# Keys and context mix as single float32 products in a gated cross-attention and expert kernel

## The chip, the cores and the metric

The kernel runs on one core of a Trainium2 chip. The metric is the device time of one execution in microseconds (us), as the median of several runs. The profile shows one more execution, taken by the hardware profiler.

## The reference, cut to what matters

A block of two residual parts over 32 batches of 100 tokens with 512 channels. The first part is cross-attention with 16 heads of 128 channels onto 361 context rows of 256 channels; the second is a layer of 32 experts, of which each token takes 4. The change touches two products of the first part only.

```python
q = (hidden_states @ Wq).reshape(B, Sq, H, D)
k = (encoder_hidden_states @ Wk).reshape(B, Skv, H, D)
v = (encoder_hidden_states @ Wv).reshape(B, Skv, H, D)
q = rmsnorm(q, gq)
k = rmsnorm(k, gk)
scores = jnp.einsum('bqhd,bkhd->bhqk', q, k) * scale
attn = jax.nn.softmax(scores, axis=-1)
out = jnp.einsum('bhqk,bkhd->bqhd', attn, v)
...
return out @ Wo
```

The kernel does not form v. It mixes the context rows with the probabilities first (attn times context) and multiplies the mix by Wv after that, which gives the same values. The two products that the change is about are the keys (context times Wk) and this mix.

## The kernel before

**Units.** The attention part is cut into 128 units: 16 pairs of batches, and in each pair 2 batches times 4 groups of 4 heads, so 8 units (`l` is 0 to 7) per pair. Each engine runs its own program of `steps(s, l)`, once for the first pair, in a hardware loop (`Fori`) for the 14 pairs in between, once for the last pair, and then six steps more that empty the pipeline. Semaphores alone tie the engines together. The order on each engine is written out by hand.

**One step on TensorE (PE)** works on four units at once. For the newest unit it makes the raw keys (`raw_keys`, L1157): for each of three tiles of context rows (t) and two halves of the context channels (c) a product with 512 columns into `ps_k`, so six products per unit. Between them it transposes the keys of the unit before (`transpose_keys`), and at i = 1, 3 and 5 it does short pieces of other work, such as the transposes of the next batch's context (`transpose_ctx`, L1089). Then comes the mix of the unit three steps back (`mix_context`, L1230): for two halves of the channels (c) and three tiles of context rows (t) a product with 400 columns, so six products again. Then the transposes of probabilities (`transpose_probs`), the scores of the unit before in two pieces (`scores(0)`, `scores(1)`, L1226), the product with Wv (L1298), in four of the eight steps the queries (L1111), and in two of the eight steps the product with Wo (L1284).

**Three products for one.** Each raw-key product and each mix product is made of three float32r matmuls of halves. An operand `a` is kept as `hi`, which is `a` rounded to float32r, and `lo`, which is `a - hi`, also in float32r. The sum is hi\*lo + hi\*hi + lo\*hi. All other matmuls of the attention part take plain float32 operands (the transposes as well).

**Who makes the halves.** VectorE (DVE) splits Wk once, ahead of the first unit (L865, L867). It splits the transposed context as it takes it out of PSUM (`drain_ctxT`, L836 and L838), two chunks per batch. It splits the transposed probabilities of each unit: `pT_hi` at L937 and `pT_lo` at L957, both in its step after ScalarE (ACT) has moved them from PSUM to `pT_whole` (`drain_probs`, L731). GpSimd (POOL) splits the context rows of each batch (`split_ctx`, L556). The `whole` tensors lie on the same memory as the `lo` tensors, which overwrite them.

**Around it.** DVE's step holds, in this order: short drains, the sum of squares of the raw keys (L915), the maxima of scores(0), the normalised keys `kn` (L926), `pT_hi`, the residual and its statistics (at l = 3 and 7), the copy to `oT` (L950), the maxima of scores(1), `pT_lo`, and the normalised rows `xn2` (at l = 3 and 7). PE starts a new unit's keys only when `kn` of the unit before is there (`kn_ready`), since both use `ps_k`. It starts the mix behind `pT_split` and `ctx_split`.

After the attention part come the routing of tokens to experts and 132 expert tiles, on which the change has no part.

Of the kernel before, what the change touches and what calls it, by code (L numbers as in the profile page):

```python
# [6 lines left out]
fp32 = mybir.dt.float32  # L7
f32r = mybir.dt.float32r
bf16 = mybir.dt.bfloat16
i32 = mybir.dt.int32  # L10
# [41 lines left out]
def flamingo_block(nc, x, ctx, g_xattn, g_ffn, wq, wk, wv, wo, gq, gk,  # L52
# [29 lines left out]
    with ctxstack as outer:  # L82
        def sem(name):
            return outer.enter_context(nc.semaphore(name))
# [23 lines left out]
        def sb(name, shape, dt=fp32):  # L108
            return attn.enter_context(nc.sbuf_tensor(name, shape, dt))
# [4 lines left out]
        whole = ExitStack()  # L114
        wk_whole = whole.enter_context(nc.sbuf_tensor("wk_whole", [128, CC, H * D], fp32))
        ctx_whole = whole.enter_context(nc.sbuf_tensor("ctx_whole", [128, 2, KT, DC], fp32))
        pT_whole = whole.enter_context(nc.sbuf_tensor("pT_whole", [128, KT, GH * SQ], fp32))
        whole.close()
        wk_lo = sb("wk_lo", [128, CC, H * D], f32r)
        ctx_lo = sb("ctx_lo", [128, 2, KT, DC], f32r)  # L120
        pT_lo = sb("pT_lo", [128, KT, GH * SQ], f32r)
        ctx_hi = sb("ctx_hi", [128, 2, KT, DC], f32r)
        pT_hi = sb("pT_hi", [128, KT, GH * SQ], f32r)
        wk_hi = sb("wk_hi", [128, CC, H * D], f32r)
# [15 lines left out]
        ctxT_hi = sb("ctxT_hi", [128, 2, CC, KT * 128], f32r)  # L140
        ctxT_lo = sb("ctxT_lo", [128, 2, CC, KT * 128], f32r)
# [141 lines left out]
        wk_split = sem("wk_split")  # L283
        ctxT_rounded = sem("ctxT_rounded")
        ctx_split = sem("ctx_split")
        pT_rounded = sem("pT_rounded")
        pT_split = sem("pT_split")
# [92 lines left out]
        parts = [(slice(0, 128), slice(0, KT - 1)), (slice(0, KROWS[-1]), slice(KT - 1, KT))]  # L380
        probs_use = {}
# [20 lines left out]
        def ctx_rows_in(eng, batch, slot):  # L402
            full = SK // 128
            src = rows(ctx, batch)
            eng.dma_start(ctx_whole[:, slot, 0:full, :],
                          src[0:full * 128, :].rearrange("(t p) c -> p t c", p=128)).then_inc(ctx_loaded[slot], 16)
            eng.dma_start(ctx_whole[0:KROWS[-1], slot, full, :], src[full * 128:SK, :]).then_inc(ctx_loaded[slot], 16)
# [23 lines left out]
        def _(sp):  # L431
# [10 lines left out]
            sp.dma_start(wk_whole[:], wk.rearrange("(c p) n -> p c n", p=128)).then_inc(wk_loaded, 16)  # L442
# [81 lines left out]
        def _(pool):  # L524
# [10 lines left out]
            pool.memset(ctxT_hi[:, :, :, SK:].bitcast(i32), 0).then_inc(consts_ready, 1)  # L535
            pool.memset(ctxT_lo[:, :, :, SK:].bitcast(i32), 0).then_inc(consts_ready, 1)
            pool.wait_ge(consts_ready, 6)
# [17 lines left out]

            def split_ctx(slot, batch):  # L556

                pool.wait_ge(ctxT_rounded, CC * (batch + 1))
                pool.sem_inc(pool_turns, 1)
                for rows_, ts in parts:  # L560
                    pool.tensor_copy(ctx_hi[rows_, slot, ts, :], ctx_whole[rows_, slot, ts, :]).then_inc(ctx_split, 1)
                pool.wait_ge(ctx_split, 4 * batch + 2)
                pool.sem_inc(pool_turns, 1)
                for rows_, ts in parts:
                    pool.tensor_tensor(ctx_lo[rows_, slot, ts, :], ctx_whole[rows_, slot, ts, :],
                                       ctx_hi[rows_, slot, ts, :].bitcast(fp32), ALU.subtract).then_inc(ctx_split, 1)
# [5 lines left out]
            def steps(s, l):  # L572
# [33 lines left out]
                for at, rel in ((1, 0), (5, 1)):  # L606
                    if l == at and s.cur:
                        split_ctx(rel, 2 * p + rel)
# [88 lines left out]
        def _(act):  # L697
# [29 lines left out]
            def steps(s, l):  # L727
                p = s.pair
                n = UNITS * p + l
                def drain_probs(t):  # L730
                    drain(pT_whole[0:KROWS[t], t, :], lambda bank: bank[0:KROWS[t], 0:GH * SQ], GH * SQ)  # L731
# [31 lines left out]
                if s.unit(l - 2):  # L763
                    for t in range(KT):
                        drain_probs(t)
                    probs_use[s.place, l] = uses.count
# [43 lines left out]
        def _(dve):  # L810
# [22 lines left out]
            def drain_ctxT(slot, batch):  # L833
                for c in range(CC):
                    next_full()
                    dve.tensor_copy(ctxT_hi[:, slot, c, 0:SK], ps_dve[:, 0:SK]).then_inc(ctxT_rounded, 1)  # L836
                    dve.wait_ge(ctxT_rounded, CC * batch + c + 1)
                    dve.tensor_tensor(ctxT_lo[:, slot, c, 0:SK], ps_dve[:, 0:SK],  # L838
                                      ctxT_hi[:, slot, c, 0:SK].bitcast(fp32), ALU.subtract).then_inc(dve_drained, 1)
# [24 lines left out]
            dve.wait_ge(wk_loaded, 16)  # L864
            dve.tensor_copy(wk_hi[:], wk_whole[:]).then_inc(wk_split, 1)  # L865
            dve.wait_ge(wk_split, 1)
            dve.tensor_tensor(wk_lo[:], wk_whole[:], wk_hi[:].bitcast(fp32), ALU.subtract).then_inc(wk_split, 1)  # L867
            drain_query_sums(0)

            def steps(s, l):  # L870
# [62 lines left out]
                if s.unit(l - 2):  # L933
                    use = probs_use[s.place, l]
                    dve.wait_ge(act_drained, use + (p - 1) * ACT_USES if s.place == "loop" else use)
                    for rows_, ts in parts:
                        dve.tensor_copy(pT_hi[rows_, ts, :], pT_whole[rows_, ts, :]).then_inc(pT_rounded, 1)  # L937
# [16 lines left out]
                if s.unit(l - 2):  # L954
                    dve.wait_ge(pT_rounded, 2 * (n - 2) + 2)
                    for rows_, ts in parts:
                        dve.tensor_tensor(pT_lo[rows_, ts, :], pT_whole[rows_, ts, :],  # L957
                                          pT_hi[rows_, ts, :].bitcast(fp32), ALU.subtract).then_inc(pT_split, 1)
# [112 lines left out]
        def _(pe):  # L1071
# [17 lines left out]
            def transpose_ctx(slot, batch_of_slot, c):  # L1089
                pe.wait_ge(ctx_loaded[slot], 32 * (batch_of_slot + 1))  # L1090
                bank = dve_use()
                for t in range(KT):
                    rows_ = KROWS[t]
                    last = transpose(bank[:, 128 * t:128 * t + rows_],
                                     ctx_whole[0:rows_, slot, t, 128 * c:128 * c + 128], rows_)
                last.then_inc(dve_full, 1)
# [28 lines left out]
            pe.wait_ge(consts_ready, 7)  # L1125
# [17 lines left out]
            pe.wait_ge(wk_split, 2)  # L1143
            def steps(s, l):
# [6 lines left out]
                kT_uses, mix_uses = [], []  # L1151

# [252 lines left out]
```

## Time and profile before

| what | us |
|---|---|
| median of 3 timed runs | 3918.69 |
| lowest and highest of them | 3913.45, 3927.09 |
| span of the profiled execution | 3922.0 |
| the same, from the first keys to the last (39 to 2790) | 2751 |
| PE busy over the whole span | 3761.0 |
| DVE, ACT, POOL busy over the whole span | 1676.2, 1435.5, 1606.6 |

Busy time is the time in which at least one instruction of the engine runs. The records of matmuls overlap: a matmul's duration is the time from its start to its last result, and the next one starts before that. What a matmul costs the engine is therefore the distance from its start to the start of the next, not its duration. A float32 matmul of the program appears as two records.

### The profile page before, as it was taken

Reading aid. Unit: us, or ns where it says so; the run is one execution under the profiler, and the core shown is the slowest. Engines: PE = TensorE matmul, PEld = TensorE weight load, DVE = VectorE, ACT = ScalarE, POOL = GpSimd, SP = SyncE. Lnnn points to the kernel's source line nnn. Section 1 sums busy time; section 2 is a strip of 40 time slices with the busy share of each in tenths; the row PEclk is TensorE's granted clock in tenths of the full one; section 3 lists DMA queues with packets and bytes.
Section 4 is the critical chain, followed back from the end, with each engine's and each line's share of the span. In section 5 each row is a group of like instructions: output and inputs, shape, how many; then the busy total and the mean of one; then the engine's idle time right before and its main releaser. Section 6 shows DMA issues by size and latency. Waiting matters only on the chain.

```text
span 3922.0 us, 58031 instructions
## 1 busy us (share of the span) xinstructions
PE 3761.0 (96%) x18456; PEld 2670.6 (68%) x18457; DVE 1676.2 (43%) x2983; ACT 1435.5 (37%) x3094; POOL 1606.6 (41%) x1655
## 2 busy tenths in 40 slices
PE   7999999999999999999999999999948999999998
PEld 6778787777778787777778787777735444444443
DVE  3454535444454535444454535444475222222222
ACT  2444444433444444433444434334301222222222
POOL 3443434433343534433343434433332444444444
PEclk9999999999999999999999999999968999999999
DMA  4000000000000000000000000000022455665331
GB/s 150 11 15 16 11 15 14 15 13 13 21 11 15 14 12 14 15 13 15 19 11 15 14 12 14 15 13 15 5 78 71 106 134 139 176 151 136 74 75 32
DMA packets 103188, 167.78 MB, mean 43 GB/s; under 512 B 12513, under 2 KB 56911, under 8 KB 102499
## 3 DMA queue, kind: packets, MB, share of 16 engines
q0 software_dynamic: 29936, 63.53, 8.2%
q1 hardware_dynamic: 73075, 101.50, 8.1%
q8 instruction: 159, 2.61, 0.3%
q14 instruction: 18, 0.15, 0.0%
HBM read 125.02 MB, written 48.32 MB: 44 GB/s over the span
## 4 chain that ended last, share of the span: by engine, by line
PE 87%; DVE 5%; DMA 3%; issue 2%; ACT 2%; POOL 1%; SPq 0%; POOLq 0%; DVEq 0%; ACTq 0%
PE ps_k L1161 13%; PE ps_dve L1284 11%; PE ps_act L1235 11%; PE ps_s L1351 11%; PE ps_act L1111 9%; PE ps_act L1087 8%; PE ps_s L1226 8%; PE ps_dve L1298 4%; PE ps_k L1373 3%; PE ps_dve L1373 3%; PE ps_dve L1120 2%; DMA out<-o_tile,scatter_now 2%; PE ps_dve L1320 1%; PE ps_dve L1087 1%; PE ps_s L1349 1%
## 5 line engine op out<-in xcount | busy, mean ns | idle before, releaser
L709 ACT ACTIVATE kT<-ps_act 128x361 f32<-128x361 f32 x512 | 241.3, 473 | 690.2 <-PE ps_act L1087 690.2
L1351 PE MATMUL ps_s<-w_ring,xT_tile 128*128 x1056 | 490.3, 607 | 0.0
L577 POOL TENSOR_TENSOR p_inv<-p_sum,minus_one 100x2 f32<-100x2 f32 x256 | 198.2, 774 | 700.8 <-ACT probs L744 699.2
L1284 PE MATMUL ps_dve<-wo_sb,oT 128*100 128x512 f32 x1024 | 444.8, 592 | 0.7 <-DVE oT L950 0.7
L877 DVE TENSOR_REDUCE s_max<-ps_s 100x2 f32<-100x722 f32 x256 | 231.9, 906 | 435.1 <-PE ps_s L1226 435.1
L1161 PE MATMUL ps_k<-wk_lo,ctxT_hi 128*128 128x512 f32 x768 | 375.9, 490 | 21.4 <-DVE oT L950 15.0
L670 POOL DMA_INDIRECT out<-o_tile,scatter_now x132 | 210.5, 1595 | 411.6 <-issue 277.0
L581 POOL TENSOR_TENSOR probs<-probs,p_inv 100x722 f32<-100x722 f32 x256 | 367.2, 1435 | 20.1
L1226 PE MATMUL ps_s<-kT,qT 128*100 128x361 f32 x1024 | 357.5, 471 | 10.3 <-ACT probs L744 5.9
L1111 PE MATMUL ps_act<-xT,wq_sb 128*128 128x200 f32 x2048 | 362.9, 336 | 0.7 <-DVE xT L843 0.7
L915 DVE TENSOR_REDUCE k_ss<-kn 128x12 f32<-128x1536 f32 x128 | 224.4, 1753 | 321.6 <-ACT kn L758 320.6
L1111 PEld LDWEIGHTS ps_act<-xT,wq_sb 128*128 128x128 f32 x2048 | 350.1, 192 | 8.8 <-issue 7.5
L1351 PEld LDWEIGHTS ps_s<-w_ring,xT_tile 128*128 128x128 f32 x1056 | 190.5, 190 | 220.7 <-issue 220.7
L1284 PEld LDWEIGHTS ps_dve<-wo_sb,oT 128*100 128x100 f32 x1024 | 168.4, 167 | 252.6 <-issue 251.8
L744 ACT ACTIVATE probs<-ps_s,s_bias,rq 100x361 f32<-100x361 f32 x512 | 329.0, 649 | 8.7 <-DVE s_bias L879 8.7
L1057 DVE TENSOR_SCALAR g_min<-ps_s 128x256 f32<-128x256 f32 x132 | 56.0, 424 | 592.2 <-PE ps_s L1351 592.2
L1161 PE MATMUL ps_k<-wk_hi,ctxT_lo 128*128 128x512 f32 x768 | 306.6, 399 | 0.0
L1161 PE MATMUL ps_k<-wk_hi,ctxT_hi 128*128 128x512 f32 x768 | 304.6, 397 | 0.0
L592 POOL TENSOR_TENSOR rk<-k_se,minus_half 128x12 f32<-128x12 f32 x128 | 294.0, 2297 | 10.6
L1235 PE MATMUL ps_act<-pT_lo,ctx_hi 128*128 128x400 f32 (+1 forms) x768 | 267.6, 348 | 4.3 <-DVE pT_lo L957 4.0
L1235 PE MATMUL ps_act<-pT_hi,ctx_lo 128*128 128x400 f32 (+1 forms) x768 | 265.5, 346 | 0.0
L1235 PE MATMUL ps_act<-pT_hi,ctx_hi 128*128 128x400 f32 (+1 forms) x768 | 264.8, 345 | 0.0
(185 smaller groups left out, 6371.3 us busy)
## 6 DMA issues: line engine op xcount, KB each, us to landing
w_ring<-in_L_ffn_w_gate SPq DMA_DIRECT2D x32, 512.0 KB, 3.9
w_ring<-in_L_ffn_w_up SPq DMA_DIRECT2D x32, 512.0 KB, 5.1
w_ring<-in_L_ffn_w_down SPq DMA_DIRECT2D x32, 512.0 KB, 6.6
ctx_whole<-in_ctx SPq DMA_DIRECT2D x32, 256.0 KB, 2.7
x_in<-in_x SPq DMA_DIRECT2D x32, 200.0 KB
x<-in_x SPq DMA_DIRECT2D x32, 200.0 KB
out<-x SPq DMA_DIRECT2D x32, 200.0 KB
xn_rows<-xn SPq DMA_DIRECT2D x32, 200.0 KB
```

Source lines behind the costliest of these rows:

```text
L581: pool.tensor_tensor(pr, pr, p_inv[:, 2 * hp:2 * hp + 2].unsqueeze(2) .broadcast_to([SQ, 2, SK]), ALU.mult).then_inc(probs_ready, 1)
L592: pool.tensor_tensor(rk[:].rearrange("p t h -> p (t h)"), k_se[:].rearrange("p t h -> p (t h)"), minus_half[:, 0:KT * GH], ALU.pow).then_i ...
L709: act.activation(dst, src(bank), ACT.Copy, **({} if scale is None else {"scale": scale}))\
L744: act.activation(probs[:, h, :], ps_s[0:SQ, j, 0:SK], ACT.Exp, bias=s_bias[:, hp, j:j + 1], scale=rq[:, g, h, r:r + 1], accum_out=p_sum[:, ...
L1087: return nc.tensor.transpose(dst, src, ident[0:size, 0:size])
L1111: last = mm(bank[:, 2 * SQ * j:2 * SQ * (j + 1)], wq_sb[:, c, D * h:D * h + D], xT[:, c, :, :].rearrange("p r q -> p (r q)"), start=(c == ...
L1161: last = mm(ps_k[:, t, :], rows_part[:, slot, c, 128 * t:128 * t + 128], weights_part[:, c, GH * D * g:GH * D * (g + 1)], start=(c == 0 an ...
L1226: last = mm(ps_s[0:SQ, j, 0:SK], qT[:, GH * mid_g + h, mid_slot, :], kT[:, h, :], start=True, stop=True)
L1235: last = mm(bank[:, 0:GH * SQ], rows_part[0:KROWS[t], old_slot, t, 128 * c:128 * c + 128], probs_part[0:KROWS[t], t, :], start=(t == 0 and ...
L1284: last = mm(bank[0:SQ, :], oT[:, h, :], wo_sb[:, h, :], start=(h == 0), stop=(h == H - 1))
L1351: last = mm(ps_gu[:, r, :], xT_tile[:, r, c, :], wr[:, ds(w + c * 2 * F, 2 * F)], start=False, stop=(c == MC - 1))
L1373: last = mm(ps_o[1 - r][:], hidT[:, 1 - r, c, :], wr[:, ds(wb + MC * 2 * F + c * DM, DM)], start=False, stop=(c == FC - 1))
```

## The change

Each product of the keys and each product of the mix becomes one float32 matmul in place of three float32r matmuls. The `hi` and `lo` tensors and all instructions that make them are taken out, on DVE and on POOL, with their five semaphores. ScalarE's drain, the loads of the context and of Wk write straight to what the matmuls read. The order of work on each engine is otherwise the same. Ahead of the mix PE waits for the ScalarE drain of the probabilities in place of `pT_split` and `ctx_split`, and ahead of the first unit for the load of Wk in place of `wk_split`.

```diff
-        wk_lo = sb("wk_lo", [128, CC, H * D], f32r)
-        ctx_lo = sb("ctx_lo", [128, 2, KT, DC], f32r)
-        pT_lo = sb("pT_lo", [128, KT, GH * SQ], f32r)
-        ctx_hi = sb("ctx_hi", [128, 2, KT, DC], f32r)
-        pT_hi = sb("pT_hi", [128, KT, GH * SQ], f32r)
-        wk_hi = sb("wk_hi", [128, CC, H * D], f32r)
+        wk_sb = sb("wk_sb", [128, CC, H * D])
+        ctx_sb = sb("ctx_sb", [128, 2, KT, DC])
+        pT = sb("pT", [128, KT, GH * SQ])
...
-            def split_ctx(slot, batch):
-
-                pool.wait_ge(ctxT_rounded, CC * (batch + 1))
-                pool.sem_inc(pool_turns, 1)
-                for rows_, ts in parts:
-                    pool.tensor_copy(ctx_hi[rows_, slot, ts, :], ctx_whole[rows_, slot, ts, :]).then_inc(ctx_split, 1)
-                pool.wait_ge(ctx_split, 4 * batch + 2)
-                pool.sem_inc(pool_turns, 1)
-                for rows_, ts in parts:
-                    pool.tensor_tensor(ctx_lo[rows_, slot, ts, :], ctx_whole[rows_, slot, ts, :],
-                                       ctx_hi[rows_, slot, ts, :].bitcast(fp32), ALU.subtract).then_inc(ctx_split, 1)
...
-                    dve.tensor_copy(ctxT_hi[:, slot, c, 0:SK], ps_dve[:, 0:SK]).then_inc(ctxT_rounded, 1)
-                    dve.wait_ge(ctxT_rounded, CC * batch + c + 1)
-                    dve.tensor_tensor(ctxT_lo[:, slot, c, 0:SK], ps_dve[:, 0:SK],
-                                      ctxT_hi[:, slot, c, 0:SK].bitcast(fp32), ALU.subtract).then_inc(dve_drained, 1)
+                    dve.tensor_copy(ctxT[:, slot, c, 0:SK], ps_dve[:, 0:SK]).then_inc(dve_drained, 1)
...
-            dve.wait_ge(wk_loaded, 16)
-            dve.tensor_copy(wk_hi[:], wk_whole[:]).then_inc(wk_split, 1)
-            dve.wait_ge(wk_split, 1)
-            dve.tensor_tensor(wk_lo[:], wk_whole[:], wk_hi[:].bitcast(fp32), ALU.subtract).then_inc(wk_split, 1)
...
-                if s.unit(l - 2):
-                    use = probs_use[s.place, l]
-                    dve.wait_ge(act_drained, use + (p - 1) * ACT_USES if s.place == "loop" else use)
-                    for rows_, ts in parts:
-                        dve.tensor_copy(pT_hi[rows_, ts, :], pT_whole[rows_, ts, :]).then_inc(pT_rounded, 1)
...
-                if s.unit(l - 2):
-                    dve.wait_ge(pT_rounded, 2 * (n - 2) + 2)
-                    for rows_, ts in parts:
-                        dve.tensor_tensor(pT_lo[rows_, ts, :], pT_whole[rows_, ts, :],
-                                          pT_hi[rows_, ts, :].bitcast(fp32), ALU.subtract).then_inc(pT_split, 1)
...
-            pe.wait_ge(wk_split, 2)
+            pe.wait_ge(wk_loaded, 16)
...
-                    for rows_part, weights_part in ((ctxT_hi, wk_lo), (ctxT_hi, wk_hi), (ctxT_lo, wk_hi)):
-                        last = mm(ps_k[:, t, :], rows_part[:, slot, c, 128 * t:128 * t + 128],
-                                  weights_part[:, c, GH * D * g:GH * D * (g + 1)],
-                                  start=(c == 0 and weights_part is wk_lo),
-                                  stop=(c == CC - 1 and rows_part is ctxT_lo))
+                    last = mm(ps_k[:, t, :], ctxT[:, slot, c, 128 * t:128 * t + 128],
+                              wk_sb[:, c, GH * D * g:GH * D * (g + 1)], start=(c == 0), stop=(c == CC - 1))
...
-                        for rows_part, probs_part in ((ctx_hi, pT_lo), (ctx_hi, pT_hi), (ctx_lo, pT_hi)):
-                            last = mm(bank[:, 0:GH * SQ],
-                                      rows_part[0:KROWS[t], old_slot, t, 128 * c:128 * c + 128],
-                                      probs_part[0:KROWS[t], t, :], start=(t == 0 and probs_part is pT_lo),
-                                      stop=(t == KT - 1 and rows_part is ctx_lo))
+                        last = mm(bank[:, 0:GH * SQ], ctx_sb[0:KROWS[t], old_slot, t, 128 * c:128 * c + 128],
+                                  pT[0:KROWS[t], t, :], start=(t == 0), stop=(t == KT - 1))
...
-                    pe.wait_ge(pT_split, 2 * (n - 3) + 2)
-                    pe.wait_ge(ctx_split, 4 * (2 * p + (l - 3) // NG) + 4)
+                    pe.wait_ge(act_drained, acts.at(probs_use))
```

## Rows read from the trace of the kernel before

**Rows 1.** The page: the span, and busy time, share and instructions of each engine.

```profile
span 3922.0 us, 58031 instructions
...
PE 3761.0 (96%) x18456; PEld 2670.6 (68%) x18457; DVE 1676.2 (43%) x2983; ACT 1435.5 (37%) x3094; POOL 1606.6 (41%) x1655
```

**Rows 2.** The page: the chain that ended last, share of the span by engine.

```profile
PE 87%; DVE 5%; DMA 3%; issue 2%; ACT 2%; POOL 1%; SPq 0%; POOLq 0%; DVEq 0%; ACTq 0%
```

**Rows 3.** Stages: stretch, length, busy time (count) per engine, granted clock, DMA share, GB/s.

```profile
39.00:2790.00 2751.00, 2709.94 (x15197) 2165.05 (x15196) 1314.11 (x2083) 1154.79 (x2520) 1133.85 (x1070) 1.00 0.05 15
```

**Rows 4.** Groups by line, forms apart, PE: count | busy us, mean ns | idle before.

```profile
L1161 PE MATMUL ps_k<-wk_lo,ctxT_hi 128*128 128x512 f32 x768 | 375.9, 490 | 21.4 <-DVE oT L950 15.0 <-issue 3.4 <-DVE kn L926 2.9
```

**Rows 5.** Timeline of PE in one unit: start us, us, engine, line, names, count.

```profile
1537.39 0.48 PE L1161 MATMUL ps_k<-wk_lo,ctxT_hi 128*128 128x512 f32 x1
1537.71 0.39 PE L1161 MATMUL ps_k<-wk_hi,ctxT_hi 128*128 128x512 f32 x1
1537.94 0.40 PE L1161 MATMUL ps_k<-wk_hi,ctxT_lo 128*128 128x512 f32 x1
1538.18 0.47 PE L1087 MATMUL ps_act<-ident,kn 128*128 128x128 f32 x3
...
1541.28 0.40 PE L1161 MATMUL ps_k<-wk_lo,ctxT_hi 128*128 128x512 f32 x1
...
1541.98 0.35 PE L1235 MATMUL ps_act<-pT_lo,ctx_hi 128*128 128x400 f32 x1
...
1545.27 0.51 PE L1087 MATMUL ps_act<-ident,probs 100*128 100x100 f32 x4
```

**Rows 6.** Timeline of PE: float32 work of 361, 512 and 200 columns, after transposes.

```profile
1531.16 1.38 PE L1226 MATMUL ps_s<-kT,qT 128*100 128x361 f32 x4
1532.38 0.88 PE L1087 MATMUL ps_act<-ident,probs 100*128 100x100 f32 x8
...
1569.14 13.90 PE L1284 MATMUL ps_dve<-wo_sb,oT 128*100 128x512 f32 x32
1582.88 5.58 PE L1111 MATMUL ps_act<-xT,wq_sb 128*128 128x200 f32 x32
```

**Rows 7.** What PE waited for: us in total, times, longest.

```profile
PE ps_k L1161 <- DVE oT L950: 15.0, 11, 1.6
...
PE ps_dve L1087 <- DVE ctxT_lo L838: 8.8, 15, 1.3
PE ps_dve L1087 <- DVE xn L830: 7.9, 3, 3.6
...
PE ps_act L1235 <- DVE pT_lo L957: 4.0, 2, 2.0
```

**Rows 8.** Timeline, all engines: load for scores(1), a drain of probabilities, keys at l = 0.

```profile
1519.66 0.86 PEld L1226 LDWEIGHTS ps_s<-kT,qT 128*100 128x100 f32 x4 [0.27 <-ACT probs L744]
...
1532.92 0.90 ACT L709 ACTIVATE pT_whole<-ps_act 128x400 f32<-128x400 f32 x2 [1.01 <-PE ps_act L1087]
...
1593.01 0.49 PE L1161 MATMUL ps_k<-wk_lo,ctxT_hi 128*128 128x512 f32 x1 [1.58 <-DVE oT L950]
```

**Rows 9.** Groups by line, DVE and POOL: count | busy us, mean ns | idle before.

```profile
L957 DVE TENSOR_TENSOR pT_lo<-pT_whole,pT_hi 128x800 fp32r<-128x800 f32 (+1 forms) x256 | 191.4, 788 | 0.0
L937 DVE CAST pT_hi<-pT_whole 128x800 fp32r<-128x800 f32 (+1 forms) x256 | 126.0, 534 | 3.6 <-ACT pT_whole L709 3.5
...
L838 DVE TENSOR_TENSOR ctxT_lo<-ps_dve,ctxT_hi 128x361 fp32r<-128x361 f32 x64 | 34.3, 536 | 2.2
...
L565 POOL TENSOR_TENSOR ctx_lo<-ctx_whole,ctx_hi 128x512 fp32r<-128x512 f32 x64 | 64.6, 1032 | 5.8 <-POOL ctx_hi L561 5.8
```

**Rows 10.** Timeline of PE where the pipeline empties, with idle time and its releaser.

```profile
2812.06 0.56 PE L1087 MATMUL ps_dve<-ident,xn 100*128 100x100 f32 x4 [2.90 <-DVE xn L830]
...
2825.46 0.46 PE L1235 MATMUL ps_act<-pT_lo,ctx_hi 128*128 128x400 f32 x1 [1.93 <-DVE pT_lo L957]
```

**Rows 11.** Timeline of PE ahead of the first unit.

```profile
29.40 2.80 PE L1120 MATMUL ps_dve<-ones_col,q_sq 128*100 128x1 f32 x16 [1.29 <-DVE ctxT_lo L838]
```

More of the change, by code:

```diff
@@ L7 @@
 fp32 = mybir.dt.float32
-f32r = mybir.dt.float32r
 bf16 = mybir.dt.bfloat16
@@ L111, in flamingo_block @@
         wq_sb = sb("wq_sb", [128, MC, H * D])
[L114 to L118, printed above, removed]
-        wk_lo = sb("wk_lo", [128, CC, H * D], f32r)
-        ctx_lo = sb("ctx_lo", [128, 2, KT, DC], f32r)
-        pT_lo = sb("pT_lo", [128, KT, GH * SQ], f32r)
-        ctx_hi = sb("ctx_hi", [128, 2, KT, DC], f32r)
-        pT_hi = sb("pT_hi", [128, KT, GH * SQ], f32r)
-        wk_hi = sb("wk_hi", [128, CC, H * D], f32r)
+        wk_sb = sb("wk_sb", [128, CC, H * D])
+        ctx_sb = sb("ctx_sb", [128, 2, KT, DC])
+        pT = sb("pT", [128, KT, GH * SQ])
         wv_sb = sb("wv_sb", [128, CC, H * D])
@@ L139, in flamingo_block @@
         ln_rstd = sb("ln_rstd", [SQ, 2, 2, 1])
-        ctxT_hi = sb("ctxT_hi", [128, 2, CC, KT * 128], f32r)
-        ctxT_lo = sb("ctxT_lo", [128, 2, CC, KT * 128], f32r)
+        ctxT = sb("ctxT", [128, 2, CC, KT * 128])
         qT = sb("qT", [128, H, 2, SQ])
@@ L282, in flamingo_block @@
         wk_loaded, wq_loaded, wv_loaded, wo_loaded = (sem(f"w{c}_loaded") for c in "kqvo")
[L283 to L287, printed above, removed]
         wq0_loaded = sem("wq0_loaded")
@@ L377, in batch @@
                 return self.prev if r < 0 else (self.cur if r < 2 else self.nxt)
-        parts = [(slice(0, 128), slice(0, KT - 1)), (slice(0, KROWS[-1]), slice(KT - 1, KT))]
-        probs_use = {}
         def run(eng, steps, uses=()):
@@ L404, in ctx_rows_in @@
             src = rows(ctx, batch)
-            eng.dma_start(ctx_whole[:, slot, 0:full, :],
+            eng.dma_start(ctx_sb[:, slot, 0:full, :],
                           src[0:full * 128, :].rearrange("(t p) c -> p t c", p=128)).then_inc(ctx_loaded[slot], 16)
-            eng.dma_start(ctx_whole[0:KROWS[-1], slot, full, :], src[full * 128:SK, :]).then_inc(ctx_loaded[slot], 16)
+            eng.dma_start(ctx_sb[0:KROWS[-1], slot, full, :], src[full * 128:SK, :]).then_inc(ctx_loaded[slot], 16)
         def attention_stored(eng):
@@ L441, in _ @@
             sp.dma_start(wq_sb[:, :, 0:GH * D], wq_rows[:, :, 0:GH * D]).then_inc(wq0_loaded, 16)
-            sp.dma_start(wk_whole[:], wk.rearrange("(c p) n -> p c n", p=128)).then_inc(wk_loaded, 16)
+            sp.dma_start(wk_sb[:], wk.rearrange("(c p) n -> p c n", p=128)).then_inc(wk_loaded, 16)
             sp.wait_ge(wk_loaded, 16)
@@ L534, in _ @@
             pool.memset(ones_col[:], 1.0).then_inc(consts_ready, 1)
-            pool.memset(ctxT_hi[:, :, :, SK:].bitcast(i32), 0).then_inc(consts_ready, 1)
-            pool.memset(ctxT_lo[:, :, :, SK:].bitcast(i32), 0).then_inc(consts_ready, 1)
-            pool.wait_ge(consts_ready, 6)
+            pool.memset(ctxT[:, :, :, SK:], 0.0).then_inc(consts_ready, 1)
+            pool.wait_ge(consts_ready, 5)
             pool.affine_select(out=ident[:], in_=ident[:], compare_op=ALU.not_equal, fill=1.0, base=0,
@@ L605, in steps @@
                         norm_root(1, 2 * p + rel, rel % 2)
-                for at, rel in ((1, 0), (5, 1)):
-                    if l == at and s.cur:
-                        split_ctx(rel, 2 * p + rel)
             run(pool, steps)
@@ L730, in drain_probs @@
                 def drain_probs(t):
-                    drain(pT_whole[0:KROWS[t], t, :], lambda bank: bank[0:KROWS[t], 0:GH * SQ], GH * SQ)
+                    drain(pT[0:KROWS[t], t, :], lambda bank: bank[0:KROWS[t], 0:GH * SQ], GH * SQ)
                 def drain_keys(h):
@@ L765, in steps @@
                         drain_probs(t)
-                    probs_use[s.place, l] = uses.count
                 if s.unit(l - 1):
@@ L1094, in transpose_ctx @@
                     last = transpose(bank[:, 128 * t:128 * t + rows_],
-                                     ctx_whole[0:rows_, slot, t, 128 * c:128 * c + 128], rows_)
+                                     ctx_sb[0:rows_, slot, t, 128 * c:128 * c + 128], rows_)
                 last.then_inc(dve_full, 1)
@@ L1124, in _ @@
             query_uses = []
-            pe.wait_ge(consts_ready, 7)
+            pe.wait_ge(consts_ready, 6)
             for r in range(2):
@@ L1151, in steps @@
                 kT_uses, mix_uses = [], []
+                queries_before = s.cur if l in (0, 1, 2) else l == 7 and s.nxt
+                probs_use = acts.count - (2 if queries_before else 0)
                 if s.place == "first" and l == 3:
```

## The prediction, made before the changed kernel was run

> **What bounds the kernel now.** I read the page first: PE is busy for 96% of the span and no other engine for half of it [rows 1], and the chain that ended last lies on PE for 87% [rows 2]. A mean over stages can mislead, so the stages come next. In the 2751 us from the first keys to the last, where all of the changed work lies, PE is busy for 2709.94 us at the full clock (granted 1.00) and DVE for 1314.11, ACT for 1154.79, POOL for 1133.85 us [rows 3]. That leaves 41 us in which PE shows no work. So in this stage one us more of PE work is nearly one us more of time, and one us less on DVE or POOL is worth something only where PE waits for it. The list of PE's waits bounds that worth: the largest of this stage are 15.0 us for `oT` at L950, 8.8 us for `ctxT_lo`, 7.9 us for `xn`, 4.0 us for `pT_lo` [rows 7].
>
> The durations in the groups by line don't say what a matmul costs PE. The first of a key product's three shows a mean of 490 ns, but spans overlap, so neither this mean nor the busy sum beside it is a price [rows 4]. The timeline of one unit gives the price: the distance from start to start.
>
> **The change part by part. The keys.** A key product between transposes runs from 1537.39 to 1538.18, so 0.79 us: 0.32 for its first float32r matmul, 0.23 and 0.24 for the other two. The last product of the unit, which follows another one directly, takes 0.70 us, from 1541.28 to 1541.98 [rows 5]. So 0.09 us goes at each step from float32 work (transposes, scores) to float32r. With five products of the first kind and one of the second a unit's keys take 5 x 0.787 + 0.70 = 4.64 us (0.787 is the mean of the products in this unit; the two decimals of the rows allow it).
>
> In place of each stand two float32 records of 512 columns. The trace has these in the product with Wo: 32 records from 1569.14 to 1582.88 [rows 6], 13.74 us, so 0.4294 us each, with the step in from transposes included. Six products are 12 x 0.4294 = 5.15 us. The keys cost 0.51 us more per unit.
>
> **The mix.** Its six products run from 1541.98 to 1545.27 [rows 5], 3.29 us for 18 matmuls of 400 columns, 0.183 us each. There is no float32 row of 400 columns. The nearest on both sides are the scores, four records of 361 columns in 1.22 us (1531.16 to 1532.38), 0.305 us each, and the 512 columns above at 0.4294 [rows 6]. The slope between them is 0.124 us for 151 columns, so 39 columns above 361 give 0.337 us. The bounds are 0.305 and 0.4294; I take 0.337 since time goes with columns in all float32 rows (200 columns at L1111, the row after Wo, has 32 records and lies below 0.18 each). Twelve records are 4.04 us, 0.75 us more per unit.
>
> Together 1.26 us per unit, and there are 128 units of keys and 128 of mixes: 768 key products in [rows 4] are 6 x 128. This is **+161 us**, all on PE and so on the path. Nothing else on PE changes: its transposes, scores, Wv, queries and Wo stay as they are.
>
> At this place a rule of the Trainium skill speaks against the sum. The page "TensorE: Matmul & The Clock Gate", section "Back-to-back issue gap", gives about 131 ns per matmul for a sustained stream of weight loads and matmuls with 512 columns, and the page "FP8 and Floating Point Precision", section "TensorE Precision Notes", says that true float32 takes four passes. Four times 131 is an estimate of 524 ns for a float32 product, under the three float32r matmuls that the timeline shows, and the change would then be a gain. The trace disagrees: the two records of 512 columns take 859 ns. I go by the trace, and keep the case as rival B, worked out from rows.
>
> **DVE's splits.** Out go `pT_hi` and `pT_lo`, 126.0 + 191.4 us of DVE time, half of the work on `ctxT` (34.3 us) [rows 9], and two instructions on Wk ahead of the first unit. Most of this runs beside PE and is worth nothing; only PE's waits count.
> - The waits for `ctxT_lo`: 15 times, 8.8 us in all [rows 7]. One of them, 1.29 us like its neighbour in [rows 11], lies ahead of the first unit, so 7.5 us lie in the loop, some 0.54 each. The second chunk of the transposed context waits for the subtraction on DVE, which itself stands behind `pT_lo` (two instructions of 0.79 us on average) in the queue. Without both, DVE is some 2 us ahead: −7.5 us.
> - The waits for `pT_lo`: twice, 4.0 us in all [rows 7], where the pipeline empties; the first is in [rows 10]. The transposed probabilities are in SBUF by then, so both go: −4 us.
> - The waits for `xn`: 7.9 us, three times [rows 7]. `xn2` follows `pT_lo` in DVE's queue in two of them, the 2.90 us one among them [rows 10]. What is late next is the chain of statistics, maxima and `xn2` itself, so only the two instructions of `pT_lo`, about 1.5 us, go from each: −3 us. With less idling there the clock may fall less; I give that 1 us.
> - The 15.0 us for `oT` stay. They come 11 times, of at most 1.6 us [rows 7], and lie at the first keys of l = 0, where the hardware loop of 14 turns goes round [rows 8]; two more gaps of the keys carry no releaser at all (3.4 us, "issue" [rows 4]). So I read them as the turn of the loop, with `oT` only the last thing seen before it.
> - Ahead of the first unit each of two chunks of context loses a subtraction of 0.54 us that PE waited for (two waits of 1.29 us, the second in [rows 11]): −1 us. The split of Wk ends while PE still multiplies queries; it hides nothing and costs nothing.
>
> Sum: 7.5 + 4 + 3 + 1 + 1 = **−16.5 us**. The bounds are nothing (all these waits turn into others) and 41 us, all the idle time of the stage [rows 3], plus the tail.
>
> **POOL's split** of the context rows, 64.6 us for the subtraction [rows 9], with a rounding ahead of each,, ran beside PE; no wait of PE names it. POOL's next work, roots and probabilities, comes no later than now. Nothing. If that cover were gone, a wait for `ctx_split` would stand in the list of waits, and none does.
>
> **The new wait.** PE waits for ACT's drain of the probabilities ahead of the mix; behind it stand the mix and all of PE's step, and ACT would wait for that. The drain of one unit starts at 1532.92 [rows 8] and takes 0.90 us; the next mix starts at 1541.98 [rows 5]. Eight us of slack: nothing. The wait of 0.27 us ahead of scores(1) [rows 8], for the exponentials of scores(0), stays as well: its chain begins at scores(0), behind the mix, and no split lies in it. DMAs change their target only.
>
> **Sum.** 3922.0 + 161 − 16.5 = 4066.5 us for the profiled execution. Its span is 3.3 us above the median of 3918.69, so the median comes to **4063 us**, 3.7% more.
>
> **The rivals.**
> A. The 0.09 us that each step from transposes to float32r costs now stays when the next matmul is float32. For it: the transposes are short, and the next weights might not load in time behind them. Against it: the scores follow four transposes, and their four records take 1.22 us, which is what 361 columns would take by the slope of 512 columns through zero (4 x 0.303 = 1.21) [rows 6]. Price: 5 x 0.087 x 128 = 56 us more, 4119 us.
> B. The other side, a gain. If a float32 record cost PE no more than a float32r matmul of the same columns, two records would replace three: 12 x 0.233 + 12 x 0.183 = 4.99 us per unit in place of 7.93, 376 us less, 3526 us. It decides at the cost per column: break-even is 7.93 us for 12 x 912 columns, 0.725 ns per column, and the rows of 512 and 361 columns show 0.839 and 0.845 ns [rows 6]. The rule of the skill above would put it under that; no float32 row of the trace does.
> C. DVE's relief frees more than the named waits. All 41 us of idle time [rows 3] and the 0.27 us ahead of scores(1) in the 64 units without queries (17 us) go: 161 − 41 − 17 − 9 for tail and start = +94 us, 4013 us. Against it: the turn of the loop and the exponentials have no split in their chain.
> D. The change does what it says only in part: the waits remain and the matmuls cost as forecast, 4080 us. This is inside the forecast's own spread.
>
> **How the numbers follow.** Forecast with D: 0.82. A: 0.10. C: 0.05. B: 0.02. For an unknown effect that cancels the cost, 0.01. The forecast's spread: the mix's record by the slope is good to 0.004 us, 12 x 128 x 0.004 = 6 us; the relief may be 0 or 25 us more; keys per unit to 0.05 us, 6 us. That gives 4040 to 4085. The range goes a part of the way to A, a third of the 0.09 us and more left over: 4040 to 4100 us, which leaves out C, B and most of A, 0.17 in all. About 0.3% (12 us) is what a measurement can tell from no change. Faster than that: 0.02 (B). Within it: 0.01. Slower: 0.97.
>
> **What would show it.** In the changed profile the start-to-start distance of the records at the keys should be 0.43 us and 0.34 us at the mix; a unit's keys should take 5.15 us without its transposes and its mix 4.04 us. The first record behind transposes shows A if its distance is 0.5 us or more. The waits for `ctxT` and `pT` should be gone from PE's list, and those for `oT` and the exponentials should stand as before. DVE's busy time should fall by some 360 us with next to no effect. The prediction is wrong if a float32 record of 400 or 512 columns costs other than the scores and Wo do, if its weight loads show between the matmuls, or if the clock of the stage falls from 1.00.

## The result, and the profile after

The changed kernel takes 4114.03 us (median of 4 runs, 4111.18 to 4122.21) beside 3917.88 us (median of 4) for the kernel before: a ratio of 1.0501, 95% interval 1.0484 to 1.0518. That is 5.0% slower, 196 us. The forecast was 4063 us with a range up to 4100; the sign was right and the size too small.

The page after, with the lines that answer to [rows 1, 2]:

```profile
span 4111.6 us, 53866 instructions
...
PE 3968.6 (97%) x16920; PEld 2390.9 (58%) x16921; DVE 1327.2 (32%) x2405; ACT 1432.2 (35%) x3094; POOL 1473.3 (36%) x1526
...
PE 90%; DMA 3%; ACT 2%; issue 2%; DVE 2%; POOL 0%; SPq 0%; POOLq 0%; ACTq 0%; DVEq 0%
```

PE's busy time grew by 207.6 us, DVE's fell by 349 us, POOL's by 133 us, and the span grew by 189.6 us. So most of PE's added work is added time, and most of the work taken off DVE and POOL bought nothing. The chain moved further onto PE, from 87% to 90%.

One unit on PE after (timeline of PE: start us, us, engine, line, names, count), which answers to [rows 5]:

```profile
1638.52 1.46 PE L1174 MATMUL ps_s<-kT,qT 128*100 128x361 f32 x4
1639.82 1.02 PE L1111 MATMUL ps_k<-wk_sb,ctxT 128*128 128x512 f32 x2
1640.67 0.47 PE L1036 MATMUL ps_act<-ident,kn 128*128 128x128 f32 x3
1640.99 1.04 PE L1111 MATMUL ps_k<-wk_sb,ctxT 128*128 128x512 f32 x2
1641.87 0.47 PE L1036 MATMUL ps_act<-ident,kn 128*128 128x128 f32 x3
1642.18 1.04 PE L1111 MATMUL ps_k<-wk_sb,ctxT 128*128 128x512 f32 x2
...
1644.56 1.90 PE L1111 MATMUL ps_k<-wk_sb,ctxT 128*128 128x512 f32 x4
1646.29 4.20 PE L1182 MATMUL ps_act<-pT,ctx_sb 128*128 128x400 f32 x12
1650.33 0.51 PE L1036 MATMUL ps_act<-ident,probs 100*128 100x100 f32 x4
```

The mix is as forecast to the last digit: 1646.29 to 1650.33, 4.04 us. The keys' products are nearly so: 0.88 us between transposes (1640.99 to 1641.87), 1.73 us for the last two. What was not forecast stands in the rows between: a group of three transposes now takes 0.31 us from start to start (1641.87 to 1642.18), where it took 0.25 us before. From scores(1) to the mix a unit takes 7.77 us (1638.52 to 1646.29). The same stretch of the kernel before, from its scores(1) to the start of the mix in [rows 5], takes 6.83 us; its first rows are added here:

```profile
1535.15 1.46 PE L1226 MATMUL ps_s<-kT,qT 128*100 128x361 f32 x4
1536.17 0.67 PE L1161 MATMUL ps_k<-wk_lo,ctxT_hi 128*128 128x512 f32 x1
1536.68 0.39 PE L1161 MATMUL ps_k<-wk_hi,ctxT_hi 128*128 128x512 f32 x1
...
1537.14 0.47 PE L1087 MATMUL ps_act<-ident,kn 128*128 128x128 f32 x3
```

So the keys cost 0.94 us more per unit, not 0.51. The group of transposes that took 0.25 us is the one from 1537.14 to 1537.39. A transpose is one record (x3 for the three of a group), unlike the other float32 matmuls, which are two.

What PE waited for after (us in total, times, longest), which answers to [rows 7]:

```profile
PE ps_k L1111 <- DVE oT L904: 15.3, 11, 1.6
...
PE ps_dve L1036 <- DVE xn L796: 5.1, 2, 3.6
...
PE ps_dve L1036 <- DVE ctxT L802: 0.7, 1, 0.7
PE ps_dve L1069 <- DVE ctxT L802: 0.7, 1, 0.7
```

The waits for `ctxT_lo` and `pT_lo` are gone (the two of 0.7 us for `ctxT` are those ahead of the first unit), `xn` is down by 2.8 us, and the gaps at the turn of the loop stay at 15.3 us, each as forecast.

### The profile page after: what moved, and what is told of

The parts are those of the page before. It is cut to its first block, busy times and chain, and to the rows that moved or that the text cites. A ratio compares the mean times of both kernels' runs of the same rounds, so it can differ in the third digit from the quotient of the medians.

```text
span 4111.6 us, 53866 instructions
## 1 busy us (share of the span) xinstructions
PE 3968.6 (97%) x16920; PEld 2390.9 (58%) x16921; DVE 1327.2 (32%) x2405; ACT 1432.2 (35%) x3094; POOL 1473.3 (36%) x1526
## 4 chain that ended last, share of the span: by engine, by line
PE 90%; DMA 3%; ACT 2%; issue 2%; DVE 2%; POOL 0%; SPq 0%; POOLq 0%; ACTq 0%; DVEq 0%
PE ps_k L1111 17%; PE ps_act L1182 13%; PE ps_dve L1228 11%; PE ps_s L1295 10%; PE ps_act L1036 9%; PE ps_act L1060 8%; PE ps_s L1174 8%; PE ps_dve L1242 3%; PE ps_k L1317 3%; PE ps_dve L1317 3%; PE ps_dve L1069 2%; DMA out<-o_tile,scatter_now 2%; PE ps_dve L1264 1%; ACT probs L711 1%; PE ps_dve L1036 1%
## 5 line engine op out<-in xcount | busy, mean ns | idle before, releaser
L1111 PE MATMUL ps_k<-wk_sb,ctxT 128*128 128x512 f32 x1536 | 785.7, 607 | 21.3 <-DVE oT L904 15.3
L1182 PE MATMUL ps_act<-pT,ctx_sb 128*128 128x400 f32 (+1 forms) x1536 | 539.6, 501 | 0.3 <-ACT kT L676 0.3
L547 POOL TENSOR_TENSOR p_inv<-p_sum,minus_one 100x2 f32<-100x2 f32 x256 | 178.4, 697 | 935.9 <-ACT probs L711 935.9
L1182 PEld LDWEIGHTS ps_act<-pT,ctx_sb 128*128 128x128 f32 (+1 forms) x1536 | 291.2, 191 | 241.5 <-issue 54.4
L1036 PEld LDWEIGHTS ps_act<-ident,kn 128*128 128x128 f32 (+1 forms) x1536 | 201.0, 142 | 270.8 <-issue 261.3
L1111 PEld LDWEIGHTS ps_k<-wk_sb,ctxT 128*128 128x128 f32 x1536 | 250.1, 192 | 112.6 <-issue 84.3
L725 ACT ACTIVATE kn<-ps_k 128x1536 f32<-128x1536 f32 x128 | 185.6, 1450 | 202.0 <-PE ps_k L1111 202.0
L560 POOL TENSOR_SCALAR k_se<-k_ss 128x12 f32<-128x12 f32 x128 | 31.7, 248 | 620.8 <-DVE k_ss L874 620.8
```

What stands on the lines that cost most here:

```text
L1036: return nc.tensor.transpose(dst, src, ident[0:size, 0:size])
L1111: last = mm(ps_k[:, t, :], ctxT[:, slot, c, 128 * t:128 * t + 128], wk_sb[:, c, GH * D * g:GH * D * (g + 1)], start=(c == 0), stop=(c == C ...
L1182: last = mm(bank[:, 0:GH * SQ], ctx_sb[0:KROWS[t], old_slot, t, 128 * c:128 * c + 128], pT[0:KROWS[t], t, :], start=(t == 0), stop=(t == K ...
```

## The experiments

Two theories were tried. **F**, the prediction's: each change from float32 transposes to a float32r product costs 0.09 us that belongs to float32r, and goes when the product becomes float32. **S**: the 0.09 us is the tail of what the transposes cost, and stays whatever follows. S has the price of rival A. Beside them stood the question how much the removed splits gave back. Where the clock bears on a difference, the time lost to it is an estimate, (1 − mean granted clock) x span of the profiled execution: TensorE runs at one of two levels, 2.4 GHz (1.00) and 1.2 GHz (0.50), and at the lower one matmuls take about twice as long (rows of that stand in the next section).

**One part at a time: the keys.**

```diff
-                    for rows_part, weights_part in ((ctxT_hi, wk_lo), (ctxT_hi, wk_hi), (ctxT_lo, wk_hi)):
...
+                    last = mm(ps_k[:, t, :], ctxT[:, slot, c, 128 * t:128 * t + 128],
+                              wk_whole[:, c, GH * D * g:GH * D * (g + 1)], start=(c == 0), stop=(c == CC - 1))
```

with the splits of Wk and of the transposed context removed and all else as before.

> The keys alone as float32 products; the mix stays in three float32r products with its splits of probabilities and context rows. Theory S (what transposes cost does not depend on what follows them): six key products cost 6 x (0.859 - 0.70) = 0.95 us more per unit, 122 us in all, less about 8 us of waits for ctxT that go: near 4030 us. Pricing of the prediction (0.09 us of each step from transposes to float32r is a price of float32r and goes with it): 0.51 us per unit, 65 us less 8: near 3975 us.

Measured: 4031.09 us (4028.97 to 4032.43), ratio 1.028 (1.0257 to 1.0303), 113 us more than before. Theory S had 4030, the prediction's pricing 3975. The 113 us are 9 us below the 122 us of matmuls, about what the waits for `ctxT_lo` were. Its timeline of PE shows the group of transposes at 0.31 us and a product at 0.88 us:

```profile
1573.98 1.02 PE L1150 MATMUL ps_k<-wk_whole,ctxT 128*128 128x512 f32 x2
1574.84 0.47 PE L1077 MATMUL ps_act<-ident,kn 128*128 128x128 f32 x3
1575.15 1.04 PE L1150 MATMUL ps_k<-wk_whole,ctxT 128*128 128x512 f32 x2
1576.03 0.47 PE L1077 MATMUL ps_act<-ident,kn 128*128 128x128 f32 x3
...
1579.77 1.91 PE L1150 MATMUL ps_k<-wk_whole,ctxT 128*128 128x512 f32 x4
1581.12 0.74 PE L1222 MATMUL ps_act<-pT_lo,ctx_hi 128*128 128x400 f32 x1
1581.70 0.35 PE L1222 MATMUL ps_act<-pT_hi,ctx_hi 128*128 128x400 f32 x1
```

The last three rows show what the 0.09 us is. Here a float32r mix follows float32 keys. The last two key products take 1.35 us from start to start (1579.77 to 1581.12), where the changed kernel, with a float32 mix behind them, has 1.73. The first float32r record then takes 0.58 us (1581.12 to 1581.70) in place of 0.18. Nothing was gained or lost: the start of a float32r record directly behind a float32 one is shown early, and time of the record before it is counted to it, 0.4 us here. The kernel before has the same at its first key product: scores(1) takes 1.02 us there and 1.30 in the changed kernel, and the float32r record behind it 0.51 us in place of 0.23. Behind transposes, where the record ahead is the short one of a transpose, the shift is the small one, 0.09 us.

**One part at a time: the mix.**

```diff
-                        for rows_part, probs_part in ((ctx_hi, pT_lo), (ctx_hi, pT_hi), (ctx_lo, pT_hi)):
...
+                        last = mm(bank[:, 0:GH * SQ], ctx_sb[0:KROWS[t], old_slot, t, 128 * c:128 * c + 128],
+                                  pT[0:KROWS[t], t, :], start=(t == 0), stop=(t == KT - 1))
```

with the splits of the probabilities and the context rows removed, the keys as before.

> The mix alone as float32 products; the keys stay in three float32r products with their splits. Both theories: 12 x 0.337 in place of 3.29 us per unit, 0.75 us more, 96 us in all, less about 8 us for waits behind the splits of probabilities: near 4006 us. If the splits of probabilities held PE up by more than its list of waits names, down to 3990 us. The part by itself says whether the mix's record of 400 columns was priced rightly: start to start 0.337 us.

Measured: 3998.13 us (3993.75 to 4000.83), ratio 1.0198 (1.0174 to 1.0221), 80 us more than before. The timeline shows the twelve records of the mix from 1548.25 to the next transposes at 1552.29, 4.04 us, so 0.337 each:

```profile
1548.25 4.20 PE L1201 MATMUL ps_act<-pT,ctx_sb 128*128 128x400 f32 x12
1552.29 0.51 PE L1052 MATMUL ps_act<-ident,probs 100*128 100x100 f32 x4
```

The price of the mix holds (96 us). Removing the splits behind it gave back 96 − 80 = 16 us, twice the 8 us expected. Not all of it is waits: the mean granted clock is 0.984 in this profile and 0.982 in that of the kernel before, an estimated 7 us. The two parts add up: 113 + 80 = 193 us of the 196.

**The splits kept.** The changed kernel with all splitting instructions and waits put back, on spare memory, for instance on DVE:

```diff
+                    for rows_, ts in parts:
+                        dve.tensor_tensor(pT_spare[rows_, ts, :], pT[rows_, ts, :],
+                                          pT_spare[rows_, ts, :], ALU.subtract).then_inc(pT_split, 1)
...
-                    pe.wait_ge(act_drained, acts.at(probs_use))
+                    pe.wait_ge(pT_split, 2 * (n - 3) + 2)
+                    pe.wait_ge(ctx_split, 4 * (2 * p + (l - 3) // NG) + 4)
```

> The changed kernel with all splitting work, and the waits for it, kept on VectorE and GpSimd: the same instructions at the same places, in float32 and into memory that no matmul reads. What it adds to the changed kernel is what the removal of the splits gave back. By the prediction 16.5 us: 4131 us. Rival: the splits held PE up in ways its waits do not name, and gave back 28 us (218 us of added matmul time less the 190 us that the two profiles differ by): 4142 us. If the waits only turn into others: 4114 us.

Measured: 4138.91 us (4135.39 to 4141.74), 25 us above the changed kernel. That is between the two expectations. The two kernels were timed at different times, and their ratios to the kernel before (1.0558 and 1.0501, each with its interval) differ by 22 us, give or take 12, so the run doesn't decide between 16.5 and 28 us. PE's waits account for most of it:

```profile
PE ps_dve L1081 <- DVE ctxT_spare L832: 8.4, 15, 1.3
PE ps_dve L1081 <- DVE xn L824: 7.6, 3, 3.6
...
PE ps_dve L1081 <- DVE oT L944: 4.0, 15, 0.3
PE ps_act L1227 <- DVE pT_spare L951: 4.0, 2, 2.0
```

Against the changed kernel these are 7.7, 2.5, 4.0 and 4.0 us more, 18 us in all. The 4.0 us for `oT` are short (0.27 us each) and the kernel before has only one such wait. Between the two profiled executions (4134.6 and 4111.6) that leaves 5 of 23 us; what they are was not settled. The clock is not among them: its mean is 0.985 in both.

**The transposes in pairs.** In both kernels, the four groups of transposes after two key products in place of four:

```diff
-                    if mid and i < GH:
+                    if mid and i in (0, 2):
...
                         transpose_keys(i)
+                        transpose_keys(i + 1)
```

> The changed kernel with the four groups of transposes of keys in two pairs (after the first and the third key product) in place of one after each of the first four. The number of transposes is the same; the number of changes from transposes to key products is 2 in place of 4. Theory S (each transpose costs its own load of weights, 12 loads either way): no change, 4114 us within 5. Rival F (each change from transposes to a product costs a fixed 0.09 us): 2 x 0.087 x 128 = 22 us less, 4092 us.

> The kernel before with the four groups of transposes of keys in two pairs, as in after_paired. This tries the step of the prediction where it was made: that 0.09 us of each change from transposes to a float32r product is a price of that change. If it is, two changes per unit fall away: 2 x 0.087 x 128 = 22 us less, 3896 us. Theory S (the transposes' own loads of weights cost 0.105 us each, whatever follows): no change, 3918 us within 5, and in the timeline six transposes and the change behind them take 0.63 us + the step, as two groups of three did together.

Measured: 4113.16 us (4107.4 to 4115.62) for the changed kernel, 0.9 us under its unpaired form. For the kernel before 3915.13 us (median of 12), ratio 0.9992 (0.9981 to 1.0003), so at most 7 us less; theory F needed 22 us less in each. The gain of two changes fewer per unit is nothing that can be told from noise, and not 22 us, in either kernel. The rows say why. In the changed kernel six transposes take 0.63 us, twice 0.315 (timeline of PE of after_paired):

```profile
1637.42 0.79 PE L1036 MATMUL ps_act<-ident,kn 128*128 128x128 f32 x6
1638.05 1.90 PE L1111 MATMUL ps_k<-wk_sb,ctxT 128*128 128x512 f32 x4
```

In the kernel before six take 0.56 us, more than twice 0.25, and the change behind them 0.09 once (timeline of PE of before_paired: 0.32 us for the first float32r matmul, 0.24 for the second):

```profile
1533.16 0.79 PE L1087 MATMUL ps_act<-ident,kn 128*128 128x128 f32 x6
1533.72 0.48 PE L1161 MATMUL ps_k<-wk_lo,ctxT_hi 128*128 128x512 f32 x1
1534.04 0.40 PE L1161 MATMUL ps_k<-wk_hi,ctxT_hi 128*128 128x512 f32 x1
1534.28 0.39 PE L1161 MATMUL ps_k<-wk_hi,ctxT_lo 128*128 128x512 f32 x1
```

Both are 0.65 and 0.63 us for six. One and the same cost appears in the start of the float32r matmul in one kernel and in the transposes' rows in the other, which is the shift that keys_only shows.

**The transposes doubled.** Each transpose of keys issued twice, in both kernels:

```diff
-                    for t in range(KT):
+                    for t in [t for t in range(KT) for _ in range(2)]:
```

> The kernel before with each transpose of keys issued twice, to the same place: 12 more per unit, 1536 more in all, and no more changes of kind. It prices one such transpose by itself. Theory S (each costs its load of 128 columns, as two groups in after_paired showed, 0.105 us): 12 x 0.105 x 128 = 161 us more, 4080 us. Reading of the prediction (three transposes cost 0.25 us and the change to float32r 0.09 us on top): 12 x 0.083 x 128 = 127 us more, 4046 us. If only the moving columns count (0.053 us for 128 at the rate of the float32r matmuls of 512): 82 us more, 4000 us. A little less each if PE's waits for VectorE and ScalarE shrink, some 10 us.

> The changed kernel with each transpose of keys issued twice. Theory S: the same price as in the kernel before, 12 x 0.105 x 128 = 161 us more: 4275 us. If what follows the transposes set their price, the two kernels would differ by some 34 us in what the doubling adds.

Measured: 4100.41 us (4095.18 to 4105.19) in the kernel before, 182 us more; 4261.53 us (4260.7 to 4264.57) in the changed one, 147.5 us more. The expectations of S were 161 us for both. The two do differ by 34 us, the other way round than F would have it, so the totals alone confirm neither theory. The timelines give the price by itself. A group of six takes 0.62 us in the changed kernel and 0.56 in the kernel before, in both 0.31 more than a group of three there, 0.104 us per transpose and 159 us for 1536 of them:

```profile
1549.43 1.04 PE L1111 MATMUL ps_k<-wk_sb,ctxT 128*128 128x512 f32 x2
1550.31 0.78 PE L1036 MATMUL ps_act<-ident,kn 128*128 128x128 f32 x6
1550.93 1.49 PE L1069 MATMUL ps_dve<-ones_col,q_sq 128*100 128x1 f32 x16
1552.28 1.10 PE L1111 MATMUL ps_k<-wk_sb,ctxT 128*128 128x512 f32 x2
```

```profile
1570.98 0.78 PE L1087 MATMUL ps_act<-ident,kn 128*128 128x128 f32 x6
1571.60 0.47 PE L1087 MATMUL ps_dve<-ident,ctx_whole 128*128 128x128 f32 x3
...
1572.63 0.78 PE L1087 MATMUL ps_act<-ident,kn 128*128 128x128 f32 x6
1573.19 0.48 PE L1161 MATMUL ps_k<-wk_lo,ctxT_hi 128*128 128x512 f32 x1
```

The first fence is of after_doubled, the second of before_doubled. The latter also shows a group of six followed by other transposes: 0.62 us (1570.98 to 1571.60), against 0.56 us where float32r follows. The total of before_doubled is above 159 us because of a new gap in the waits of its PE, 13 times, about once per turn of the loop, with no releaser:

```profile
PE ps_act L1087 <- issue: 19.7, 13, 1.9
```

Its clock is lower as well, 0.978 in the mean against 0.982, an estimated 20 us, and the waits for `ctxT_lo` fall from 8.8 to 1.3 us. All waits of PE together are 8.5 us longer. So 159 + 8.5 + 20 is 187 us, beside 182 measured between medians and 176.6 between the profiles. after_doubled has the waits of the changed kernel within 0.1 us and a clock of 0.986 against 0.985, 2 us back; its profile is 151.2 us longer, so some 6 us stay open there. The difference of 34 us is thus for the most part the gap and the clock, not the transposes. (The third price expected, for the moving columns alone, would be 0.058 us and not 0.053 by the rows of 512 columns; at 0.104 us per transpose both are out.)

**A split moved.** The kernel before with `pT_lo` made one step later, where DVE is idle:

```diff
-                if s.unit(l - 2):
-                    dve.wait_ge(pT_rounded, 2 * (n - 2) + 2)
...
+                if s.unit(l - 3):
+                    dve.wait_ge(pT_rounded, 2 * (n - 3) + 2)
```

with the new block ahead of the sum of squares of the raw keys.

> The kernel before with the subtraction that makes pT_lo moved on VectorE from the end of a step to the next step, ahead of the sum of squares, where VectorE is idle. Nothing is taken out. It tries what the splits of the probabilities cost by their place in the queue: in the loop PE's waits for ctxT_lo (7.5 us) should go, and about 3 us of the waits for xn at the end: 3908 us. If the place costs nothing: 3918 us. If it costs as much as the mix's splits gave back in mix_only (16 us) and those waits too: 3900 us.

Measured: 4086.16 us (4084.98 to 4089.43), ratio 1.0416 (1.0403 to 1.043). A gain of 10 us was expected and a loss of 168 us, 4.2%, came. Most of it, 137 us, is in PE's waits:

```profile
PE ps_act L1235 <- DVE pT_lo L916: 137.3, 92, 3.0
```

The place looks idle on DVE, but it lies behind the short drains of the step, and those wait for short pieces that PE issues between its key products, here the gate product behind the fourth. (The copies that follow it end at 1523.6.) In the timeline `pT_lo` starts at 1523.56, when the keys end, and the mix waits 1.36 us for it:

```profile
1521.52 0.81 PE L1179 MATMUL ps_dve<-gwT,xn2T 128*100 128x32 f32 x8
...
1522.36 0.19 DVE L896 TENSOR_TENSOR logits<-ps_dve,gate_bias 100x32 f32<-100x32 f32 x1 [2.33 <-PE ps_dve L1179]
...
1523.56 1.48 DVE L916 TENSOR_TENSOR pT_lo<-pT_whole,pT_hi 128x800 fp32r<-128x800 f32 x2
...
1525.16 0.45 PE L1235 MATMUL ps_act<-pT_lo,ctx_hi 128*128 128x400 f32 x1 [1.36 <-DVE pT_lo L916]
```

The mean granted clock is 0.977 against 0.982, which is an estimate of 23 us more. So this split was mostly hidden in the kernel before by the place that it had: taking out all splits of the mix's operands gave back 16 us (mix_only), and moving this one, 1.5 us of DVE work, costs 168. No run here beat the kernel before clearly; before_paired, whose interval reaches 1.0003, is no proof of a gain.

## Why the prediction was wrong

**The step that failed: "five products of the first kind and one of the second", 0.51 us more per unit for the keys.** I took the 0.09 us at the start of each float32r product behind transposes as part of the float32r product, and let it go with it. The right price of a float32r key product is 0.70 us wherever it stands, and of a float32 one 0.859: 6 x 0.159 = 0.95 us per unit, 122 us. keys_only measured 113 us, with the waits for `ctxT_lo` gone. The paired kernels exclude the reading that each change costs something of its own, and the rows of the doubled ones give 0.104 us for one transpose in both kernels. In the kernel before part of the transposes' cost lay behind the start of the next record. The trace of the kernel before showed it already: the five products were not alike. The one behind scores(1) takes 0.97 us (1536.17 to 1537.14), not 0.787, and a step cannot be one price of float32r if it is 0.09 us behind transposes and 0.28 behind scores. The term was short by 0.44 x 128 = 56 us, which is the price of rival A. A was given 0.10, and the reason against it was bad: I compared only the scores' records, while the cost shows in the distance of the transposes. Its price came out. Of its reason, that the next weights load late behind short transposes, the runs show only that the time stands in the transposes' rows. A's own sign, a product of 0.5 us or more for its first record, was badly put as well: the products are 0.88 us for two.

**The relief was sized too small, in the other direction, and the clock is part of what was missing.** 16.5 us were forecast. The 122 + 96 = 218 us of matmuls less the 189.6 us between the two profiles leave 28. The named waits went much as forecast: 8.7 us for `ctxT_lo` (8.8 and 1.3 us before, 0.7 and 0.7 after), 4.0 for `pT_lo` and 2.8 for `xn`, 15.5 us in all. (The prediction's list of the largest waits left out 5.9 us for the exponentials; they are 5.4 after.) The clock was given 1 us. Its mean over the span is 0.982 before and 0.985 after, so by the estimate above it took 70.6 and 61.7 us, 9 us less. That leaves 4 us open. The prediction had the stage at the full clock, but the 1.00 of [rows 3] is a rounded mean. In the profile of the kernel before the clock fell to 1.2 GHz twice inside the loop, for about 10 us each. The first time it fell shortly after PE had stood still for 1.69 us at a turn of the loop, and a float32r matmul of 512 columns then took 0.43 us (889.55 to 889.98) in place of 0.23. The last row below is of the view of stretches, in the columns of [rows 3], and has the granted clock of 0.50:

```profile
888.02 0.49 PE L1161 MATMUL ps_k<-wk_lo,ctxT_hi 128*128 128x512 f32 x1 [1.69 <-issue]
...
889.55 0.63 PE L1161 MATMUL ps_k<-wk_hi,ctxT_hi 128*128 128x512 f32 x1
889.98 0.63 PE L1161 MATMUL ps_k<-wk_hi,ctxT_lo 128*128 128x512 f32 x1
...
889.50:899.00 9.50, 9.50 (x40) 8.25 (x39) 2.25 (x4) 2.98 (x8) 2.09 (x2) 0.50 0.27 86
```

That the removal of the splits raised the clock is not shown: splits_kept, with all splitting back, has 0.985 too, and before_paired has no such stretch in its loop with all splits in place.

With both put right the sum is 122 + 96 − 15.5 − 9 = 193.5 us, against 196 measured between medians and 189.6 between the two profiles.

**What held.** The bound: PE's work in the long stage, nearly all of it at the full clock, so that PE's added work is added time. The mix's 0.337 us per record, interpolated between 361 and 512 columns. POOL's split at nothing. The new wait on ACT's drain at nothing: it is not among PE's waits. The loop's turn at 15 us. Rival B fell: the float32 records of 512 columns cost 0.43 us as those of Wo had shown. The range ended at 4100 us, since it reached only part of the way to A.

**What a short matmul costs** is told by its row first. In the changed kernel 16 records at L1069, which move one column each and load 100 columns of weights, take 1.35 us from 1550.93 to 1552.28 (above), 0.084 us each; a transpose that loads 128 columns takes 0.104 us. So their price goes with the columns of weights loaded, and hardly with the columns moved. The Trainium skill, page "TensorE: Matmul & The Clock Gate", section "LDWEIGHTS (loading the stationary operand)", says that a load takes the number of its columns over 1.2 in ns, 83 and 107 ns here, and the trace agrees. By that rule a group of three costs about three loads, an estimate of 0.32 us, in either kernel, and the prediction should have read 0.25 + 0.09 as one cost. The prediction set against its sum the sustained 131 ns per matmul of 512 columns of the Trainium skill (page "TensorE: Matmul & The Clock Gate", section "Back-to-back issue gap"). The trace differs: the float32r matmuls of 512 columns stand 0.23 us apart.

## What to carry to other kernels

Price a change of number format by the distance from the start of one group of work to the start of the same group in the next round, with the neighbours that stay included, before any gap between two kinds of work is given to one of them. Three float32r matmuls of halves beat one float32 matmul here by 19% at 512 columns and by 19% at 400 (0.70 against 0.859, and 0.547 against 0.673 us), if the splits can be hidden. Whether they are hidden depends on their place in the queue of the splitting engine: moving one of them to where DVE looked idle cost 168 us.

## What the runs showed of the hardware that I had not expected

The start of a float32r matmul directly behind a float32 one is shown early, so that part of the cost of the earlier record is counted to the later one: 0.09 us behind a transpose, 0.28 behind scores of 361 columns, 0.4 behind a key product of 512. A group of three transposes therefore shows 0.31 us when transposes or float32 matmuls follow, and 0.25 us plus a late second record when float32r follows. A loop body with 96 more transposes per turn brought a gap of about 1.5 us per turn that no semaphore explains (19.7 us, 13 times), in the kernel before and not in the changed one. The changed one has fewer PE instructions; whether that is the reason was not tried.
